# Context keys and values of the latent attention projected in the two expert layers

### Which function is being tuned?

```python
x = layer_norm(x, ln_m_g, ln_m_b)          # here x is ctx_1024
lat = layer_norm(latents, ln_l_g, ln_l_b)  # and latents is the decoder's x
q = lat @ Wq
kv_input = jnp.concatenate([x, lat], axis=1)
kv = kv_input @ Wkv                         # 256 -> 2 * 1024
k, v = jnp.split(kv, 2, axis=-1)
dots = jnp.einsum('bhid,bhjd->bhij', q, k) * scale   # 16 heads of 64
attn = jax.nn.softmax(dots, axis=-1)
out = jnp.einsum('bhij,bhjd->bhid', attn, v)
```

### What does the change do?

The 128 units of the context leave the latent attention's projection, and so does its norm stage over 32 context tiles. A class `ContextFeed` holds their list. Each expert layer opens with a norm stage over 16 context tiles (two batches), which also loads the key and value weights (2 MB), and then its other stages carry units beside their own work, on TensorE, ScalarE and the DMA queue of SyncE: 32 in the routing, 18 in the gather and 14 in the norm of the top-1 layer, 32 in the routing and 32 in the gather of the capacity layer. Four PSUM banks and a ring of four staging buffers serve the units.

```diff
 def norm_rows_stage(k, tiles, dest, gamma, beta, eps, products=None, source=None, add=None, relu_eps=None, row_scale=None,
-                    destT=None, weights=(), pieces=(), prefetch=()):
+                    destT=None, weights=(), pieces=(), prefetch=(), beside=()):
...
                 sync.dma_start(tile, src).then_inc(prefetched, 16)
             if prefetch:
                 sync.wait_ge(prefetched, 16 * len(prefetch))
+            if beside:
+                k.feed.store(sync, sum(beside))
...
+            if beside:
+                k.feed.tensor(pe, sum(beside), 4)
...
                     act.wait_ge(aggregated, last[-1] + 1)
                     nc.scalar.activation(rstd[:, 0, last[0]:last[-1] + 1], mean_var[:, last[0]:last[-1] + 1, 1], ACT.Sqrt,
                                          bias=eps).then_inc(deviation, 1)
+                if beside and group < groups:
+                    k.feed.scalar(act, beside[group], 4)
...
-    with ExitStack() as held:
+    BESIDE, BESIDE_GATHER, BESIDE_NORM = (3, 9, 20), 18, (4, 4, 3, 3)
+    with ExitStack() as feeding, ExitStack() as held:
+        k.feed.open((0, 1), feeding)
...
                 sync.wait_ge(zeroed, 1)
                 sync.dma_start(k.slots_in[0:SLOTS * P, :].rearrange("(t p) c -> p t c", p=P), zeros[:]).then_inc(cleared, 16)
                 sync.wait_ge(cleared, 16)
+                k.feed.store(sync, sum(BESIDE))
...
             @block.tensor
             def _(pe):
+                k.feed.tensor(pe, BESIDE[0], 4)
                 pe.wait_ge(loaded, 16 * len(loads))
...
                 mm.then_inc(logits, 1)
+                k.feed.tensor(pe, BESIDE[1], 4)
                 pe.wait_ge(counted, NT + 1)
                 flat = "p t e -> p (t e)"
                 nc.tensor.matmul(k.ps[:, 1, 0:NT * E], upto[:, :], onehot[:].rearrange(flat), start=True, stop=False)
                 nc.tensor.matmul(k.ps[:, 1, 0:NT * E], ones[:, :], before[:].rearrange(flat), start=False, stop=True)
                 nc.tensor.matmul(k.ps[:, 2, 0:E], ones[:, :], total[:, :], start=True, stop=True).then_inc(logits, 1)
+                k.feed.tensor(pe, BESIDE[2], 4)
...
             @block.scalar
             def _(act):
+                k.feed.scalar(act, BESIDE[0], 4)
                 act.wait_ge(centred, 1)
                 nc.scalar.activation(e[:], rank[:], ACT.Exp).then_inc(exped, 1)
+                k.feed.scalar(act, BESIDE[1] + BESIDE[2], 4)
...
             @block.sync
             def _(sync):
                 k.clear_last_set(sync)
+                k.feed.store(sync, BESIDE_GATHER)
...
+            @block.tensor
+            def _(pe):
+                k.feed.tensor(pe, BESIDE_GATHER, 0)
+            @block.scalar
+            def _(act):
+                k.feed.scalar(act, BESIDE_GATHER, 0)
...
-        norm_rows_stage(k, NT, lambda t: z[:, t, :], rows[:, 1, :], rows[:, 2, :], k.eps[2], source=lambda t: z[:, t, :])
+        norm_rows_stage(k, NT, lambda t: z[:, t, :], rows[:, 1, :], rows[:, 2, :], k.eps[2], source=lambda t: z[:, t, :],
+                        beside=BESIDE_NORM)
         add_norm_stage(k, lambda t: z[:, t, :])
...
-    with ExitStack() as held:
+    BESIDE, BESIDE_GATHER = (3, 9, 20), 32
+    with ExitStack() as feeding, ExitStack() as held:
+        k.feed.open((2, 3), feeding)
...
                 sync.wait_ge(cleared, 16)
                 sync.wait_ge(prefetched, 16 * len(prefetch))
+                k.feed.store(sync, sum(BESIDE))
...
+                k.feed.tensor(pe, BESIDE[0], 4)
                 pe.wait_ge(loaded, 16 * len(loads))
...
+                k.feed.tensor(pe, BESIDE[1], 4)
                 pe.wait_ge(counted, NT)
                 flat = "p t e -> p (t e)"
                 nc.tensor.matmul(k.ps[:, 1, 0:NT * E], upto[:, :], onehot[:].rearrange(flat), start=True, stop=False)
                 nc.tensor.matmul(k.ps[:, 1, 0:NT * E], ones[:, :], before[:].rearrange(flat), start=False, stop=True).then_inc(logits, 1)
+                k.feed.tensor(pe, BESIDE[2], 4)
...
             @block.scalar
             def _(act):
+                k.feed.scalar(act, BESIDE[0], 4)
                 act.wait_ge(centred, 1)
                 nc.scalar.activation(e[:], rank[:], ACT.Exp).then_inc(exped, 1)
+                k.feed.scalar(act, BESIDE[1] + BESIDE[2], 4)
...
             @block.sync
             def _(sync):
                 k.clear_last_set(sync)
+                k.feed.store(sync, BESIDE_GATHER)
+            @block.tensor
+            def _(pe):
+                k.feed.tensor(pe, BESIDE_GATHER, 0)
+            @block.scalar
+            def _(act):
+                k.feed.scalar(act, BESIDE_GATHER, 0)
...
-    q_store = nc.dram_tensor("latent_q", [INNER, T], F32, kind="Internal").ap()
-    k_store = nc.dram_tensor("latent_k", [INNER, B * NK], F32, kind="Internal").ap()
-    values = nc.dram_tensor("latent_values", [B * NK // P, P, INNER], F32, kind="Internal").ap()
-    with nc.sbuf_tensor("la_latT", [P, CH, T], F32) as latT, nc.sbuf_tensor("la_ctxT", [P, CH, TC], F32) as ctxT:
-        with nc.sbuf_tensor("la_rows", [P, 4, C], F32) as rows, nc.sbuf_tensor("la_ctx", [P, NTC, C], F32) as ctx, \
-                nc.sbuf_tensor("la_lat", [P, NT, C], F32) as lat:
-            norm_rows_stage(k, NTC, lambda t: ctx[:, t, :], rows[:, 0, :], rows[:, 1, :], k.eps[0], source=lambda t: ctx[:, t, :],
-                            destT=lambda t: ctxT[:, :, t * P:(t + 1) * P],
-                            weights=[(rows[:], inp["L2x_rows"].partition_broadcast(P))],
-                            pieces=[(ctx[:, i * SC // P:(i + 1) * SC // P, :], inp["ctx"][:, i * SC // P:(i + 1) * SC // P, :]) for i in range(B)])
+    q_store, k_store, values = k.feed.q_store, k.feed.k_store, k.feed.values
+    with nc.sbuf_tensor("la_latT", [P, CH, T], F32) as latT:
+        with nc.sbuf_tensor("la_rows", [P, 4, C], F32) as rows, nc.sbuf_tensor("la_lat", [P, NT, C], F32) as lat:
             norm_rows_stage(k, NT, lambda t: lat[:, t, :], rows[:, 2, :], rows[:, 3, :], k.eps[0], source=lambda t: k.X[:, t, :],
-                            destT=lambda t: latT[:, :, t * P:(t + 1) * P])
+                            destT=lambda t: latT[:, :, t * P:(t + 1) * P],
+                            weights=[(rows[:], inp["L2x_rows"].partition_broadcast(P))])
...
-            def keyT(b, i, n):
-
-                at = i * n
-                return (lambda c: ctxT[:, c, b * SC + at:b * SC + at + n]) if at < SC else (lambda c: latT[:, c, b * S + at - SC:b * S + at - SC + n])
...
             units = [turned(lambda c: latT[:, c, t * BANK:(t + 1) * BANK], 0, m, q_store[m * P:(m + 1) * P, t * BANK:(t + 1) * BANK])
                      for t in range(T // BANK) for m in range(ICH)]
             for b in range(B):
-                for i in range(NK // BANK):
-                    col = b * NK + i * BANK
-                    units += [turned(keyT(b, i, BANK), INNER, m, k_store[m * P:(m + 1) * P, col:col + BANK]) for m in range(ICH)]
-                for i in range(NK // P):
-                    src = keyT(b, i, P)
-                    units += [("plain", [(slice(0, BANK), src(c), w[:, c, 2 * INNER + v * BANK:2 * INNER + (v + 1) * BANK], c == 0, c == CH - 1)
-                                         for c in range(CH)], P, values[b * NK // P + i, :, v * BANK:(v + 1) * BANK]) for v in range(INNER // BANK)]
+                col = b * NK + SC
+                units += [turned(lambda c: latT[:, c, b * S:(b + 1) * S], INNER, m, k_store[m * P:(m + 1) * P, col:col + S]) for m in range(ICH)]
+                for i in range(S // P):
+                    own = slice(b * S + i * P, b * S + (i + 1) * P)
+                    units += [("plain", [(slice(0, BANK), latT[:, c, own], w[:, c, 2 * INNER + v * BANK:2 * INNER + (v + 1) * BANK], c == 0, c == CH - 1)
+                                         for c in range(CH)], P, values[(b * NK + SC) // P + i, :, v * BANK:(v + 1) * BANK]) for v in range(INNER // BANK)]
             project_stage(k, units, [(w[:], inp["L2x_w"])])
     with nc.sbuf_tensor("la_att", [P, ICH - CH, T], F32) as att:
...
+class ContextFeed:
...
+    RING = 4
...
+        self.ready, self.copied, *self.stored = (held.enter_context(nc.semaphore(f"feed_{n}")) for n in (
+            "ready", "copied", *(f"stored{i}" for i in range(self.RING))))
...
+    def open(self, batches, held):
+        k, nc = self.k, self.k.nc
+        tiles, name = len(batches) * SC // P, f"feed{batches[0]}"
+        ctxT = held.enter_context(nc.sbuf_tensor(f"{name}_ctxT", [P, CH, tiles * P], F32))
+        w = held.enter_context(nc.sbuf_tensor(f"{name}_w", [P, CH, 2 * self.inner], F32))
+        self.staged = held.enter_context(nc.sbuf_tensor(f"{name}_staged", [P, self.RING, BANK], F32))
...
+        with nc.sbuf_tensor(f"{name}_rows", [P, 4, C], F32) as rows, nc.sbuf_tensor(f"{name}_ctx", [P, tiles, C], F32) as ctx:
```

(53 more changed lines are left out.)

### What did one profiled run look like?

The page is one execution under the profiler, slowest core; times in us unless marked ns, Lnnn a source line. Parts: engine busy times, 40 slices in busy tenths (PEclk is TensorE's granted clock), DMA queues, the critical chain, the costliest instruction groups (busy, mean ns, idle before and its releaser), DMA issues. The chain is left out here.

```text
span 5206.3 us, 69477 instructions
## 1 busy us (share of the span) xinstructions
PE 4230.2 (81%) x20468; PEld 2007.7 (39%) x20468; DVE 2901.7 (56%) x6454; ACT 2382.6 (46%) x4625; POOL 1406.0 (27%) x1234
## 2 busy tenths in 40 slices
PE   7679665675789986689599799999997978579986
PEld 5323354574432236423244333333335634312223
DVE  4458374006668841367500178787873256478876
ACT  4447241232337753246233245555551246349993
POOL 3112151221200111312000078787881212200001
PEclk9779887797879988789699899999998989679998
DMA  8555202440453426444233412121211065734321
GB/s 296 146 113 118 62 10 34 162 136 15 154 156 76 97 69 262 138 136 106 96 153 153 151 57 66 61 69 61 69 41 44 13 189 118 257 96 111 99 68 36
DMA packets 461223, 559.20 MB, mean 107 GB/s; under 512 B 80804, under 2 KB 363925, under 8 KB 448453
## 3 DMA queue, kind: packets, MB, share of 16 engines
q1 hardware_dynamic: 453440, 520.11, 33.5%
q0 software_dynamic: 6384, 32.61, 2.0%
q10 hardware_dynamic: 1068, 2.66, 0.2%
HBM read 340.80 MB, written 200.54 MB: 104 GB/s over the span
## 5 line engine op out<-in xcount | busy, mean ns | idle before, releaser
L1193 POOL TENSOR_TENSOR lc_totals<-lc_totals,lc_weights 128x1024 f32<-128x1024 f32 (+1 forms) x320 | 622.5, 1945 | 165.8 <-DVE lc_totals L1142 135.3
L1102 ACT ACTIVATE lc_weights<-ps 128x1024 f32<-128x1024 f32 x384 | 393.5, 1025 | 439.7 <-PE ps L1019 426.6
L1123 DVE TENSOR_REDUCE lc_part_max<-ps 128x2 f32<-128x1024 f32 x384 | 466.1, 1214 | 199.4 <-PE ps L999 197.8
L1019 PE MATMUL ps<-lc_q,lc_k 64*128 64x512 f32 x1536 | 395.2, 593 | 0.0
L1029 PE MATMUL ps<-lc_weights,lc_v 128*64 128x512 f32 x1536 | 371.7, 605 | 0.0
L734 DVE TENSOR_REDUCE l1x_core_part_max<-ps 128x1 f32<-128x512 f32 x512 | 316.8, 681 | 84.2 <-PE ps L558 78.2
L730 DVE CUSTOM_DVE_ANT_0 l3x_core_unused<-ps,l3x_core_mask_q 128x512 f32<-128x512 f32 x512 | 330.5, 686 | 6.9 <-DVE l3x_core_row_max L738 4.9
L693 ACT ACTIVATE l3x_core_weights<-ps 128x512 f32<-128x512 f32 x512 | 328.0, 695 | 6.6 <-PE ps L626 6.3
L189 ACT ACTIVATE proj_value<-ps 128x512 f32<-128x512 f32 (+2 forms) x352 | 180.2, 519 | 320.1 <-PE ps L159 272.6
L693 ACT ACTIVATE l1x_core_weights<-ps 128x512 f32<-128x512 f32 x512 | 266.3, 602 | 89.0 <-PE ps L626 88.8
L676 ACT ACTIVATE ps<-l3x_core_mask_k 128x512 f32<-128x512 f32 x384 | 271.0, 706 | 29.3 <-DMA l3x_core_mask_k<-in_mask_k 29.3
(11 more groups left out here) (467 smaller groups left out, 8814.7 us busy)
## 6 DMA issues: line engine op xcount, KB each, us to landing
cf_w<-in_L1f_w SPq DMA_DIRECT2D x32, 1024.0 KB, 7.2
values<-proj_value SPq DMA_DIRECT2D x112, 256.0 KB, 3.2
latent_k<-proj_value SPq DMA_DIRECT2D x96, 256.0 KB, 2.0
latent_values<-proj_value SPq DMA_DIRECT2D x96, 256.0 KB, 2.0
lc_k<-latent_k SPq DMA_DIRECT2D x32, 768.0 KB, 6.4
lc_v<-latent_values SPq DMA_DIRECT2D x32, 768.0 KB, 5.0
k_parts<-proj_parts SPq DMA_DIRECT2D x56, 384.0 KB, 2.6
q_parts<-proj_parts SPq DMA_DIRECT2D x40, 384.0 KB, 2.9
```

The lines of the kernel that those rows point to most:

```text
L1019: mm = nc.tensor.matmul(out[j], k_tile[g % RING][strip(j), i * P:(i + 1) * P], q_tile[g % RING][strip(j), :], start=False, stop=True)
L1102: nc.scalar.activation(weights[:, i % TILES, :, :], k.ps[:, B0 + (i % 2) * HEADS:B0 + (i % 2 + 1) * HEADS, 0:nq], ACT.Exp, scale=scale).th ...
L1123: nc.vector.reduce_max(own, k.ps[:, A0:A0 + HEADS, :], AX).then_inc(a_taken, 1)
L1193: nc.gpsimd.tensor_tensor(total, total, own, ALU.add).then_inc(added_by_pool, 1)
```

### What were the times without the change?

| what | us |
| --- | --- |
| median of 3 runs | 5202.84 (5201.4 to 5209.31) |
| the profiled execution's own time | 5208.15 |
| its span in the trace | 5206.3 |
| TensorE busy | 4230.2 (81%) |
| VectorE busy | 2901.7 (56%) |
| ScalarE busy | 2382.6 (46%) |
| GpSimd busy | 1406.0 (27%) |

### What was predicted before the run?

TensorE was taken to bound the latent projection and be nearly idle in the expert stages receiving units. 5203 - 266 removed + 58 norms + 28 top-1 layer + 63 capacity layer = 5086, taken as 5088 us, range 5062 to 5118.

### Faster or slower?

New time over old: 0.9776, so faster.

| what | before | after |
| --- | --- | --- |
| median, us | 5205.98 (5201.4 to 5209.31, 4 runs) | 5091.84 (5085.64 to 5096.03, 4 runs) |
| span of the profiled execution, us | 5206.3 | 5094.2 |
| TensorE busy, us | 4230.2 (81%) | 4249.6 (83%) |
| VectorE / ScalarE / GpSimd busy, us | 2901.7 / 2382.6 / 1406.0 | 2899.7 / 2381.9 / 1406.3 |

The ratio is 0.9776, with a 95% interval of 0.9764 to 0.9788: 2.2% faster, 114 us. No engine has less work (VectorE and ScalarE are within 2 us of before); TensorE's busy time even grew by 19 us.

The account below looks back on a forecast made before the run.

Parts of the forecast that it names:

- What is taken out: Latent attention: 128 of 224 projection units leave, 221 us, plus the context's norm, 48 us less some 3: 266 us removed.
- The two context norms: Each expert layer gets a norm stage of 16 tiles, half of 48 us plus landing and tail: about 29 us, 58 in both.
- The top-1 layer: Carried units lengthen its routing by about 14 us, gather by 5 and norm by 9, the norm with ScalarE's copies ahead of deviations.
- The capacity layer's routing: Stores begin only after the weights land; with a ring of four, units come 20 us late, 20 more follow: about 34 us.
- The capacity layer's gather: This 31 us stage gets 32 units, 55 us at TensorE, and a store: 29 us longer.
- The clock: Expert layers: TensorE stays at half clock, units cost 3.43 us each, time about 5237 us; chance of slower by over 0.2%: 0.03.

### Why was the prediction right, and the sizes that were a little off?

The main cause of the measured 114 us: 128 projection units, which took 218.5 us in a stage that TensorE bounded, were laid under stages that GpSimd and VectorE bounded, where they lengthen the stages by only 94.5 us; doing the context's norm in two stages of the expert layers gives back 12.5 us of the 124. With the same units in stages of their own, and all else of the change kept, the kernel took 5220.81 us, 0.3% more than before the change.

- **What is taken out.** Forecast: 221 us of units and 45 us of norm, from 1.73 us for each unit of four passes. Measured: 218.5 and 43.4.
- **The two context norms.** Forecast 58 us, from half of the old norm plus its fixed landing and tail; measured 55.9.
- **The top-1 layer.** Forecast 14, 5 and 9 us, as TensorE's own need against each stage's length. Measured 16.9, 5.4 and 9.2. With the matrix product left out, but each copy and store kept, the three stages were back at 57, 31 and 21 us, so it was TensorE's time. In the norm stage the forecast also named ScalarE's copies ahead of each deviation. The trace has that wait (VectorE waits 8.8 us for the deviations, the first for 6.2), but with copies that found their data ready the stage took 21 us: the copies cost by waiting for TensorE, not by themselves.
- **The capacity layer's routing.** Forecast: stores begin only when the prefetched weights have landed, some 38 us into the stage, a ring of four makes the count matmuls 20 us late, 34 us in all. Measured: stores from 38.7 us, count matmuls 20.9 us late, 30.8 us in all. With ten staging buffers the count matmuls came 15 us earlier and the stage took 76.5 us instead of 88.7. With SyncE's wait moved behind the stores it took 87.7: what holds the stores back is the 10 MB of weights ahead of them, and not the wait instruction. In the kernel before, these weights and the 2 MB of zeros written before them kept the DMA share at 1.00 from 4 to 34 us into the stage, and the last of them landed 38 us into it. The Trainium skill, page "DMA: Bandwidth & Descriptors", section "Queues, rings and completion order", says that each DMA engine takes the descriptors of one ring in ring order. The trace with the moved wait agrees: SyncE issued the weights and the stores alike, and the first store, issued at 13.6 us, landed at 39 us, when the last weights had.
- **The capacity layer's gather.** Forecast 29 us, all TensorE; measured 32.2. TensorE is busy 56.65 of 61 us, so the step holds. Of the 3.2 us between them 2.1 are the base: the forecast took the stage before as 31 us, and from its first transfer it lasts 28.9. The rest is about what TensorE stood for one copy (1.2 us), while ScalarE waited 5.9 us in all for stores. What the forecast left out is that stores and gathered rows share the DMA engines: even with the matrix product left out the stage took 44 us where it took 28.9 before the change, with 16 stores in 27 us during the gather and 16 in 11 us after it.
- **The clock.** The strongest way to a slower kernel was a TensorE that stays at the half clock of 1.2 GHz; the granted clock was 0.84 to 1.00 in the carrying stages. It rose 3.1 to 4.9 us after the first unit in the routings and gathers (3.5 us in the projection of before), and was already up when the top-1 layer's norm began.

The sum was 5086 and the forecast 5088 us against 5091.84 measured. The mis-sized terms are 4 us too much removed, 3.5 too little for the top-1 layer, 2 too much for the context norms, 3 too much for the capacity layer's routing and 3 too little for its gather. That is some 11 us one way and 5 us the other, and a stretch of stages that the change left alone moved by 8 us, so a forecast within 4 us of the measured time is in part luck.

### What carries over to other kernels?

Work that depends on inputs alone is worth moving when its engine is idle elsewhere for a known time: price each target stage as the larger of its own chain and the moved engine's busy time, plus the tail of the last copy and store (3 to 5 us here) and any wait of that engine, and what exceeds the old length comes back. Here 231 us of work laid beside others showed as 94.5. Before choosing how much goes where, look at what shares a queue or a program order with the moved work's outputs: a short ring of buffers turns a late first store into a wait of the engine that the original stage needs next, and six more staging buffers made that stage 12 us shorter and the kernel 19 us faster by the medians, of which the traces show 15 us in the stages that carry units. Moving the wait without moving the traffic won nothing.

### What did the runs show of the hardware?

The granted clock of TensorE fell while it was busy all the time. Busy time by stretch in the kernel after, in the top-1 layer's routing: units up to 945.3, then the logits, matmuls of 8 columns, up to 955.3, then units again.

```profile
942.00:946.00 4.00, 4.00 (x16) 2.18 (x14) 0.00 (x0) 1.15 (x3) 0.63 (x1) 0.94 0.65 208
946.00:949.00 3.00, 3.00 (x29) 3.00 (x29) 0.00 (x0) 1.38 (x2) 0.00 (x0) 1.00 1.06 356
949.00:952.00 3.00, 3.00 (x18) 3.00 (x17) 0.00 (x0) 0.00 (x0) 0.00 (x0) 0.56 1.02 342
952.00:955.00 3.00, 3.00 (x16) 3.00 (x15) 0.00 (x0) 0.00 (x0) 0.00 (x0) 0.50 0.14 50
955.00:959.00 4.00, 4.00 (x7) 1.93 (x7) 2.87 (x12) 0.40 (x2) 0.00 (x0) 0.50 0.50 192
959.00:963.00 4.00, 4.00 (x10) 1.57 (x10) 1.83 (x11) 1.28 (x3) 0.00 (x0) 0.93 0.28 108
```

With the clock at 1.00, 29 of the narrow matmuls fit in 3 us; then the clock fell to 0.50 without a gap in TensorE's busy time and only 16 to 18 fit, and the nine units behind them began at the half clock and took 17.9 us, 2.4 us more than nine units take at the full one. The capacity layer's logits, matmuls of 16 columns between units, show the same: TensorE busy throughout, and the clock down 3.5 us after they began. In the kernel before, the top-1 layer's logits ran 13.8 us at 0.50 without ever raising it. In the run with the matrix product left out, TensorE was busy 32.01 of 57 us with narrow matmuls and the clock was 0.50 throughout. So here a TensorE that the profile shows busy was no sign of a clock that is up, and a burst of narrow matmuls between wide ones cost a second slow start. That the width of the matmuls is the reason was not tried by itself.

The gather of rows weighs on the DMA engines very differently in the two layers, 0.25 of their time at 70 GB/s in the top-1 layer and 0.52 at 70 GB/s in the capacity layer, both in the kernel before. What makes the difference was not tried and stays open.
